# Reordering the state-space stage and the weight folding of an eight-layer model kernel

## The edit

The order of the loads changes, three short matmuls on zeros are put ahead of the first transposes, and the projection is written half by half. The taps read the projection in PSUM and not a padded copy in SBUF. The first butterfly of the up and gate weights becomes the sum of two products with `had` and `had_minus` on TensorE. Column scales no longer multiply the folded weights; they are per-partition scales of the Tanh and of the product behind it, in each feed-forward layer. The gates are computed by Tanh as (tanh(z/2) + 1), with the halves moved into other constants. The down weights' butterfly stays on GpSimd in pieces of half the width, and its product and scaling go to TensorE and VectorE inside the feed-forward layer, as does `wo_a`.

```diff
 def make_plan():
     plan += [("nT", 0, s) for s in range(HALVES)] + [("ssm", 0)]
-    plan += merged(onward(0, 0), onward(0, 1), 10, apart=True)
+    plan += [(name, 1, s) for name in ("stats", "norm") for s in range(HALVES)]
+    plan += [("fold_down", i) for i in range(HALVES)]
+    for stage in merged(onward(0, 0)[2:], onward(0, 1)[2:], 8, apart=True):
+        plan.append(stage)
+        if stage[:3] == ("hid", 1, 0) and stage[3] < HALVES:
+            plan.append(("fold_down", HALVES + stage[3]))
+        if stage == ("hid", 1, 1, 0):
+            plan.append(("wo_a",))
...
             TensorE
+                        for _ in range(3):
+                            nc.tensor.matmul(score[0].t[:, 0, :], rest[:, 0, 0:P], rest[:, 0, :], start=True, stop=True)
...
-                def fold_wide(w, k):
-                    b, src = score[1], (up_w, gate_w)[w][0]
-                    pe.wait_ge(*butterfly.at(("ug", w)))
-                    for n in range(2):
-                        last = nc.tensor.matmul(b.t[:, n, :], had[:, :], src[:, k, n * T:n * T + T], start=True, stop=True)
+                def fold_wide(i):
+                    w, k, n = folds[i]
+                    b, cols = fold_bank(i), slice(n * T, n * T + T)
+                    product(b.t[:, :], [(had[:, :], stage_ug[:, w, 0, cols]),
+                                        ((had, had_minus)[k][:, :], stage_ug[:, w, 1, cols])])\
...
             TensorE, ssm
+                        for c in range(CT):
+                            b, dst = conv_banks[c]
+                            last = product(dst[:, tokens(s)], [(ssm_in[:, k, c * P:c * P + P], nT[:, k, tokens(s)]) for k in range(DK)])
...
-                    for c in range(CT):
-                        to_heads(c)
-                        if c == 2:
-                            wo_a()
-                        if c >= 2:
-                            to_out(c - 2)
-                        if c in (1, 2):
-                            fold_wide(*folds[c])
-                    to_out(CT - 2)
-                    fold_wide(*folds[CT - 1])
-                    to_out(CT - 1)
-                    for i in range(2):
-                        fold_down(i)
+                    to_heads(0)
+                    to_heads(1)
+                    fold_wide(2)
+                    fold_wide(3)
+                    to_heads(2)
+                    to_out(0)
+                    fold_wide(4)
+                    to_heads(3)
+                    to_out(1)
+                    fold_wide(5)
+                    to_out(2)
+                    to_out(3)
+                    fold_wide(6)
+                    fold_wide(7)
...
             VectorE, ssm
-                        y, v = conv[:, c % 2, :], padded[c % 2]
-                        for k in range(TAPS - 1):
-                            last = nc.vector.scalar_tensor_tensor(y, v[:, k:k + T], conv_w[:, c, k:k + 1], y, ALU.mult, ALU.add)
+                        b, v = conv_banks[c]
+                        y = conv[:, c % 2, :]
+                        for k in range(TAPS - 2, -1, -1):
+                            d = TAPS - 1 - k
+                            last = nc.vector.scalar_tensor_tensor(y[:, d:], v[:, 0:T - d], conv_w[:, c, k:k + 1], y[:, d:],
+                                                                  ALU.mult, ALU.add)
...
-                    drain(b, nc.vector.tensor_scalar(z, b.t[0:SSM_HEADS, :], dt_b[:, :], None, op0=ALU.add))
-                    link(nc.vector.tensor_scalar(r, z, 0.0, None, op0=ALU.max))
-                    nc.vector.scalar_tensor_tensor(z, r, -2.0, z, ALU.mult, ALU.add).then_inc(*ssm_dve.next("z"))
+                    link(nc.vector.tensor_scalar(r, b.t[0:SSM_HEADS, :], dt_b[:, :], 0.0, op0=ALU.add, op1=ALU.max))
+                    nc.vector.scalar_tensor_tensor(z, r, -2.0, b.t[0:SSM_HEADS, :], ALU.mult, ALU.add).then_inc(*b.dve.next("dt"))
...
             VectorE, hid (and two Tanh of half the width on ScalarE, with scale=ff_scale[:, 1, ...])
+                    if MIXED[l] == "ffn":
+                        for c in range(2):
+                            ts = slice(c * H, c * H + H)
+                            last = nc.vector.scalar_tensor_tensor(hidden[s][:, 2 * j + c, :], b.t[:, 1, ts],
+                                                                  ff_scale[:, 0, 2 * j + c:2 * j + c + 1], gate[:, ts],
+                                                                  ALU.mult, ALU.mult)
...
             ScalarE, ssm
-                        nc.scalar.activation(padded[c % 2][:, TAPS - 1:], b.t[:, :], ACT.Copy)\
-                        nc.scalar.activation(sg[:, 2 * i:2 * i + 2, :], b.t[:, :, :], ACT.Sigmoid).then_inc(*b.act.next(("gates", i)))
+                        nc.scalar.activation(sg[:, 2 * i:2 * i + 2, :], b.t[:, :, :], ACT.Tanh, scale=0.5)\
+                    nc.scalar.activation(e, z, ACT.Exp, bias=dt_b[:, :]).then_inc(*ssm_act.next("e"))
+                    nc.scalar.activation(blank[:, :], values_[0][:, 0, 0, 0:1], ACT.Ln).then_inc(*ssm_act.next("table"))
...
             GpSimd, prepare
-                    pool.wait_ge(*fold_in.at("all"))
-                    for w in range(2):
-                        src, dst = stage_ug[:, w], (up_w, gate_w)[w][0]
-                        combine([src[:, k, :] for k in range(DK)], [dst[:, k, :] for k in range(DK)], ("ug", w))
                     pool.wait_ge(*down_in.at("all"))
                     src, dst = stage_down, down_w[0]
                     for bit in (1, 2, 4):
-                        a, b = (v.rearrange("p (a two b) d -> p two a (b d)", two=2, b=bit) for v in (src, dst))
-                        combine([a[:, 0], a[:, 1]], [b[:, 0], b[:, 1]], "down")
+                        for d in range(2):
+                            cols = slice(d * P, d * P + P)
+                            a, b = (v[:, :, cols].rearrange("p (a two b) d -> p two a b d", two=2, b=bit) for v in (src, dst))
+                            combine([a[:, 0], a[:, 1]], [b[:, 0], b[:, 1]], "down")
-                    for w, k in folds:
-                        pool.wait_ge(*score[1].act.at(("fold", w, k)))
-                        v = (up_w, gate_w)[w][0][:, k, :]
-                        alone(folded, "ug", nc.gpsimd.tensor_tensor, v, v, ff_scale[:, w, :], ALU.mult)
-                def scale_down():
...
             SyncE, loads in order: x half, ident, x half, ssm_in, vectors, then
-                fetch(fold_in, "all", whole([(stage_ug, "ff_ug"), (had, "had"), (ff_sign, "ff_sign"), (ff_scale, "ff_scale"),
-                                             (ff_out, "ff_out"), (mem_w, "mem_w")]))
+                fetch(ssm_gate_in, "all", whole([(ssm_gate, "ssm_gate")]))
                 fetch(down_in, "all", whole([(stage_down, "ff_down")]))
+                fetch(sign_in, "all", whole([(had, "had"), (ff_sign, "ff_sign"), (mem_w, "mem_w")])
+                      + [(ff_out[:, :], d["ff_out"][:, 0, :])])
+                fetch(fold_in, "all", whole([(stage_ug, "ff_ug")]))
+                fetch(late_in, "all", whole([(spread, "spread"), (ssm_out, "ssm_out")]))
+                sp.dma_start(ff_scale[:, :, :], d["ff_scale"][0:1, :, :].rearrange("o w (j p) -> p (o w) j", p=P),
+                             allow_slow_non_contiguous=True).then_inc(*scale_in.next("all", 16))
+                fetch(first_in, "all", whole([(loc_q, "loc_q"), (loc_kv, "loc_kv"), (loc_mem, "loc_mem")]))
```

More of the change, by code:

```diff
@@ L626, in wait_stacked @@
                 engine.wait_ge(*pool_stacked.at(l))
-        folds = [(w, k) for w in range(2) for k in range(DK)]
+        folds = [(w, k, n) for w in range(2) for k in range(DK) for n in range(2)]
         with nc.Block() as block:
@@ L878, in hid @@
                         else:
-                            pe.wait_ge(*folded.at("ug"))
+                            for u in range(len(folds) - 2, len(folds)):
+                                pe.wait_ge(*fold_bank(u).act.at(("fold", u)))
                             pe.wait_ge(*ring("nT", l, s).act.at(("nT", l, s)))
@@ L897, in down @@
                     if not i:
-                        pe.wait_ge(*folded.at("down"))
+                        pe.wait_ge(*down_folded.at("down"))
                     for t in range(HT):
@@ L952, in ssm, with to_dt @@
                             last.then_inc(*b.fill(("gates", c // 2), "act"))
[L953 to L956, removed]
+                    def to_dt(c):
+                        b = single[0]
+                        if c == 0:
+                            b.wait_free(pe)
                         pe.wait_ge(*ssm_x.at(c))
@@ L959, in ssm @@
                                                 start=c == 0, stop=c == CT - 1)
-                    last.then_inc(*b.fill("dt", "dve"))
-                    fold_wide(*folds[0])
-                    pe.wait_ge(*first_in.at("all"))
+                        if c == CT - 1:
+                            last.then_inc(*b.fill("dt", "dve"))
```

(100 more changed lines are left out.)

167 lines of the change are left out of this document (81 added, 86 removed).

## The computation

```python
def _L0_attn_a_ref(hidden_states, ...):              # state-space, INNER 512, 8 heads of 64
    projected = einsum('bld,cd->blc', hidden_states, in_proj_w)
    conv_out = silu(b + sum over 4 taps of w[:, k] * projected shifted by 3 - k tokens)
    gate = sigmoid(einsum('bld,cd->blc', hidden_states, gate_proj_w))
    X = conv_out.reshape(batch, seqlen, 8, 64)
    dt = softplus(einsum('blhp,hp->blh', X, dt_w) + dt_b)
    a = exp(dt[..., None] * -exp(A_log));  u = dt[..., None] * B * X
    s = scan of s = a * s + u over the tokens
    y = C * s + D * X
    return einsum('blc,dc->bld', y.reshape(batch, seqlen, INNER) * gate, out_proj_w)

def _L0_ffn_ref(x, SU_ug, SU_dp, Wscale_ug, Wscale_dp, W_up, W_gate, W_down):   # 256 -> 1024 -> 256
    x = fwht(x * SU_ug) / 64                          # Walsh-Hadamard transform over 256
    x_up = x @ W_up.T * (Wscale_ug[:1024] * 64)
    x_gate = x @ W_gate.T * (Wscale_ug[1024:] * 64)
    x = fwht(silu(x_gate) * x_up * SU_dp) / 64        # over 1024
    return x @ W_down.T * (Wscale_dp * 64)
```

## Where the time went without the edit

| | |
|---|---|
| time, median of 3 | 812.26 us |
| profiled execution: span of the slowest core | 809.5 us (cores 798.9 to 809.5) |
| busy in the span: PE, DVE, ACT, POOL | 649.0, 422.0, 283.8, 165.5 us |
| granted TensorE clock, 20 to 30, 30 to 40, 40 to 50 us | 1.00, 0.82, 0.50 |
| the same, 50 to 60, 60 to 70, 70 to 80, 80 to 90 us | 0.67, 0.50, 0.98, 1.00 |
| DMA engines' busy share, 10 to 40 us | 0.94 to 1.01 |
| DMA engines' busy share, 40 to 50 us | 0.09 |
| last channel block's gate product ends | 77.7 us |
| all DMA packets of the hardware queue | 24592 packets, 17.3% of 16 engines' span |

### One profiled run, no edit

The page is one execution under the profiler, slowest core; times in us unless marked ns, Lnnn a source line. Parts: engine busy times, 40 slices in busy tenths (PEclk is TensorE's granted clock), DMA queues, the critical chain, the costliest instruction groups (busy, mean ns, idle before and its releaser), DMA issues.

```text
span 809.5 us, 10562 instructions; the slowest of 8 cores (798.9 to 809.5 us)
## 1 busy us (share of the span) xinstructions
PE 649.0 (80%) x3964; PEld 374.3 (46%) x3964; DVE 422.0 (52%) x809; ACT 283.8 (35%) x449; POOL 165.5 (20%) x235
## 2 busy tenths in 40 slices
PE   4669798229999999966965979998996599844988
PEld 2216587102444448841433556645574144432556
DVE  3977525328988823456872442381222787444312
ACT  2362312003677771120643542044100067610610
POOL 1853703001345100120120131020001111230100
PEclk9857999555999999985997899979687599976999
DMA  8900001550010000084006005000200300144000
GB/s 257 326 10 1 0 1 21 66 59 2 2 56 3 2 2 1 0 162 74 2 2 78 2 2 65 14 2 11 50 0 11 49 2 3 24 53 43 3 1 13
DMA packets 25714, 29.86 MB, mean 37 GB/s; under 512 B 6216, under 2 KB 22088, under 8 KB 24896
## 3 DMA queue, kind: packets, MB, share of 16 engines
q1 hardware_dynamic: 24592, 26.70, 17.3%
q0 software_dynamic: 1072, 2.49, 1.9%
HBM read 14.68 MB, written 0.26 MB: 18 GB/s over the span
## 4 chain that ended last, share of the span: by engine, by line
PE 64%; DVE 14%; DMA 7%; SPq 4%; issue 4%; ACT 4%; POOL 2%; DVEq 0%; ACTq 0%; POOLq 0%
PE score L636 16%; PE pv L831 10%; PE score L807 9%; PE row L756 8%; PE row L636 7%; DVE peaks L1185 7%; DMA stacks<-part 6%; PE row L903 6%; SPq L617 4%; DVE exact L1275 2%; PE score L913 1%; PE row L842 1%; PE row L643 1%; PE score L978 1%; POOL stacks L1535 1%
## 5 line engine op out<-in xcount | busy, mean ns | idle before, releaser
L1185 DVE TENSOR_REDUCE peaks<-row 128x1 f32<-128x512 f32 (+3 forms) x352 | 201.8, 624 | 98.7 <-PE row L756 58.9
L1404 ACT ACTIVATE probs<-score 128x1024 f32<-128x1024 f32 (+1 forms) x168 | 165.2, 983 | 81.2 <-PE score L807 58.2
L756 PE MATMUL row<-stacks 96*128 96x512 bf16 (+3 forms) x352 | 124.8, 422 | 59.9 <-DMA stacks<-part 56.0
L636 PE MATMUL score<-nT,wide 128*128 128x256 f32 x432 | 111.3, 414 | 7.9 <-issue 4.9
L807 PE MATMUL score<-stacks 99*128 99x256 bf16 (+1 forms) x672 | 110.2, 281 | 1.6 <-DMA stacks<-peak_part 0.8
L831 PE MATMUL pv<-probs,values 128*17 128x256 f32 (+1 forms) x1344 | 103.7, 381 | 6.5 <-ACT oT L1425 5.1
L636 PEld LDWEIGHTS score<-nT,wide 128*128 128x128 f32 x432 | 86.9, 207 | 29.2 <-issue 17.3
L807 PEld LDWEIGHTS score<-stacks 99*128 99x128 bf16 x672 | 59.9, 101 | 56.9 <-issue 47.0
L756 PEld LDWEIGHTS row<-stacks 96*128 96x128 bf16 x352 | 36.1, 105 | 101.0 <-issue 49.3
L1535 POOL TENSOR_TENSOR peak_rest<-peak_rest,peak_part 8x128 f32<-8x128 f32 x44 | 18.3, 417 | 309.0 <-ACT peak_rest L1417 308.9
L1241 DVE SCALAR_TENSOR_TENSOR silu_g<-silu_g,score 128x512 f32<-128x512 f32 x28 | 19.3, 688 | 100.6 <-ACT silu_g L1434 100.6
(11 more groups left out here) (173 smaller groups left out, 767.5 us busy)
## 6 DMA issues: line engine op xcount, KB each, us to landing
stacks<-part SPq DMA_DIRECT2D x81, 128.0 KB
stacks<-peak_part SPq DMA_DIRECT2D x132, 2.0 KB
stacks<-in_ff_ug SPq DMA_DIRECT2D x1, 2048.0 KB, 10.4
stacks<-part POOLq DMA_DIRECT2D x15, 128.0 KB, 5.7
probs<-in_ff_scale SPq DMA_DIRECT2D x1, 1024.0 KB, 12.3
stacks<-in_ff_down SPq DMA_DIRECT2D x1, 1024.0 KB, 15.6
wide<-in_mod_in SPq DMA_DIRECT2D x1, 1024.0 KB, 13.0
wide<-in_mod_up SPq DMA_DIRECT2D x1, 1024.0 KB, 15.3
```

The source lines that it names most:

```text
L636: last = nc.tensor.matmul(dst, w, v, start=i == 0, stop=i == len(pairs) - 1)
L756: last = nc.tensor.matmul(b.t[:, 0:keys - k0], queries(l, s, g)[0:STACK, h, t * P:t * P + P], keys_of(l)[0:STACK, head_of_keys(kind, h), k ...
L1185: ins = nc.vector.tensor_reduce(peaks[:, m // 4 % 2, h % 4, t:t + 1], b.t[:, 0:keys], AX.X, ALU.max, negate=True)
L1404: nc.scalar.activation(probs[:, n % 2, :, q0:], b.t[:, :, :].rearrange("p a (b t) -> p (a b) t", b=2)[:, :, q0:], ACT.Exp, scale=(8.0 if M ...
```

## Forecast, written ahead of the run

TensorE was taken to bound the kernel from 87.43 us on, a dependent state-space chain before that. Gains of 14, 3 to 5, 4, 6 and 1 to 2 us, stated as 29 to 31, less 5, left 26: 786 us, range 776 to 797.

## Timing with the edit

Change in run time: -2.7%.

| | before | after |
|---|---|---|
| time, median | 812.26 us | 791.01 us (784.73 to 793.54) |
| ratio of after to before | | 0.9731, 95% interval 0.9676 to 0.9786 |
| profiled execution's own time | 809.81 us | 784.73 us |
| span of the slowest core | 809.5 us | 782.6 us |
| spans of all cores, median | 800.1 us | 776.1 us |

The changed kernel is 2.7% faster. TensorE is busy as long as before; VectorE is busy 17.4 us less and GpSimd 25.6 us less.

What follows compares the result with a forecast made beforehand.

Steps and rivals of the forecast that it cites:

- Taps, 14 us forecast: State-space stage: with taps reading PSUM, four blocks of 2.4 us, 9.6 us in place of 24.1 us, 14 us gained.
- Taps starting 3 to 5 us sooner: Before the taps: the projection's early first half and the dropped copies start the taps 3 to 5 us sooner.
- From the last tap's end to the loop: Taps to channel loop: dropping the add, the Sigmoid load and the wait for Ln's table cuts 14.7 to 10 to 11 us.
- Channel loop, 6 us: Channel loop: four unblocked blocks of 3.56 us need 14.3 us against 20.7 us, 6 us gained.
- From the loop's end to that matmul: Loop to first feed-forward matmul: 9.7 us become about 8 as the down weights' scaling leaves GpSimd, 1 to 2 us gained.
- Giving back 5 us: Feed-forward layer: it would start from the halved clock, with wo_a and the down folds inside it, costing 5 us.
- The sum: Whole front end: gains stated as 29 to 31 us, less 5 given back, leaving 26 us.
- The scale load in 4-byte elements: Loads: if its 2,048 pieces held later loads until after 90 us, the first SiLU would wait; time about 817 us.

## Afterwards

### Why the prediction was right, and which of its steps failed

The forecast was 786 us in a range of 776 to 797, and 791.01 was measured, from 812.26 before. The front end of the kernel, a dependent chain from the layer norm over the convolution taps, the step sizes and the channel loop to the first feed-forward matmul, was named as the place, and it is: that matmul comes 24.1 us sooner in the median core, and the median core's span is 24.0 us shorter. The main cause is the taps. VectorE's twelve tap operations had both inputs in SBUF and took 24.1 us together, those that ran wholly beside GpSimd's additions 2.8 us each; with one input in PSUM all twelve take 9.0 us, 0.75 us each. With only the taps put back into SBUF in the changed kernel, the first feed-forward matmul came 11.55 of the 24.1 us later and the median core's span was 7.5 us longer. By the slowest core, which the metric counts, this is not shown: that kernel's ratio to the kernel before was 0.9739 (0.9615 to 0.9863), the changed kernel's 0.9731.

The Trainium skill's page "SBUF — State Buffer" (section "Who interferes with whom") has the rule that a VectorE instruction with two SBUF inputs contends with a GpSimd instruction that reads SBUF, and one with at most one SBUF input does not, outside VectorE's two-port modes. The traces agree: a tap took 0.76 us with a PSUM input beside GpSimd, 2.8 us with both in SBUF beside it, and 0.78 us with both in SBUF when GpSimd was held back.

Point by point:

- **Taps, 14 us forecast: 15.1 us in the slowest cores (24.1 to 9.0), 14.85 us in the median core.** Right, in mechanism and size. But the gain is only kept because the step sizes behind the taps were rewritten too. With the tap change alone in the old kernel the last tap came 12.65 us sooner and the first feed-forward matmul only 4.7; the ratio was 0.9885 (0.9822 to 0.9948). The step-size operations, all in SBUF on 8 partitions, had slid under GpSimd's additions and took up to 2.71 us each in place of 0.68. The forecast had no term for this.
- **Taps starting 3 to 5 us sooner: failed, 1.2 us.** The step supposed that an early first half and dropped copies would pass straight through. On TensorE both halves' transposes stand ahead of the projection, and 20 matmul records of 256 columns ahead of the first complete block. Writing the projection whole brought the first tap 0.75 us sooner, and nothing at the first feed-forward matmul (2.3 us later): TensorE was busy without a gap up to the step sizes.
- **From the last tap's end to the loop, 4 us forecast: 3.95 us in the slowest cores (14.66 to 10.71), 4.3 us in the median core.** Right in size, but not for the reasons given. The forecast took it all from a dropped addition, a dropped Sigmoid table load and a wait for Ln's table (it counted three table loads there; the old kernel has four, the changed one three). With the first butterfly on GpSimd again and all of these edits kept, the stretch took 13.7 us in the median core, against 10.36 in the changed kernel and 14.66 in the old one. So 3.3 of the 4.3 us hang on the first butterfly having left GpSimd: 1.7 in VectorE's operations, 1.6 in the product that spreads the step sizes, which ran at a lower granted clock. The edits that the forecast names were not run one by one.
- **Channel loop, 6 us: failed, 3.2 us in the slowest cores (20.7 to 17.5), and it did not matter by itself.** The step counted four blocks of 3.56 us; the third and fourth waited for small matmuls behind folds. With those matmuls moved ahead the loop took 14.2 us, and the first feed-forward matmul stayed where it was (62.6 against 62.85 us): from 39 us on TensorE alone sets the pace. From the loop's end to that matmul 0.5 us was gained (9.73 to 9.25), where 1 to 2 were forecast.
- **Giving back 5 us: too much, 0.65 us** from the first feed-forward matmul to the first transfer of queries and keys into their stacks, behind that layer, in the median core (46.95 to 47.6 us). The clock was forecast to be halved when that layer starts; in the changed kernel every core shows 1.00 from 50 us on, and TensorE had been busy without a gap there from 40 us on.
- **The sum.** The terms given add up to 28 to 31 us, not 29 to 31, and less 5 they leave 23 to 26; the forecast took the upper end. That the front gave 24 us is in part luck: the start of the taps and the loop fell 2 to 4 and 3 us short, and almost nothing had to be given back.
- **The scale load in 4-byte elements as the way to a slower kernel: not so.** The hardware queue carries 1,920 packets more (24592 to 26512), most of them probably this load's, and issuing the load behind it took 13.3 us on SyncE's queue:

```profile
10.16 0.58 SPq L1748 DMA_DIRECT2D ff_scale<-in_ff_scale  x1
10.79 13.30 SPq L1724 DMA_DIRECT2D small<-in_loc_q  x1
```

  The scales were used at 54.56 us without a wait, and that next load is first needed at 110 us.

The measured median lies 5 us above the forecast although the front gave 24 of 26 us. The metric is the slowest of eight cores, and that core was 6.6 us above the median core in one execution and 14.4 and 13.9 us above it in two others (784.73, 793.54 and 791.01 us at median spans of 776.0, 777.0 and 775.0 us). In those executions it had the lowest or nearly the lowest granted clock (0.876, 0.871, 0.868, where most cores show 0.883 or more). The old kernel scatters as much: its slowest core was 9.4 us above the median core in its profiled execution, and 3.5 to 15.7 us in 17 later ones.

What stays open: with the taps back in SBUF the first feed-forward matmul came 11.55 us later, with the butterfly back on GpSimd 2.85 us later; the rest of the 24.1 us is not split further. And putting the first butterfly back on GpSimd cost these 2.85 us, yet the median core's span is 771.2 to 772.5 us there, some 4 us less than the changed kernel, and its ratio to the kernel before is 0.9567 (0.9504 to 0.9629), below the changed kernel's 0.9731 (0.9676 to 0.9786). The two were measured in different sessions, each beside the kernel before. That this part of the change is worth anything is thus not shown, and it may cost time.

About 3 us of the 4 lie between the first transfer into the query and key stacks and the first row scores, the products of queries with keys (41.15 to 37.85 us), whose code is the same. Two other variants of the changed kernel, the one with the projection written whole and the one with the small matmuls moved ahead, also ended at 770 us, with a first feed-forward matmul at best 0.25 us earlier. From that matmul to the end the changed kernel takes 713.25 us, its four variants 704.95 to 709.0, the one with the taps in SBUF among them, which is why 11.55 us at the matmul are 7.5 at the end. The code there is equal, and no run tells the cause.

### What to carry to other kernels

Before a VectorE operation is moved or shortened, look at what GpSimd does beside it, and at how many of its inputs are in SBUF: if both are, try reading one from PSUM, which here brought a tap from 2.8 to 0.75 us. Then ask what will slide under GpSimd's work next: here the tap change alone kept 4.7 of 12.65 us. And when a loop gets gaps, look at the chain of waits before reordering it: here TensorE was busy from end to end, and closing gaps of 3.3 us moved the next layer by 0.25 us.

### What the runs showed of the hardware

- A VectorE operation on only 8 partitions is slowed beside GpSimd as one on 128 is: 2.71 us in place of 0.68. So is a TENSOR_SCALAR with one SBUF input: 2.62 us in place of 0.41. The Trainium skill's page "SBUF — State Buffer" (section "Who interferes with whom") counts `tensor_scalar` among the operations that can take the shared ports in a two-port mode, which fits.
- The slowed operation takes on the period of GpSimd's: 1.71 us beside 512-column pieces of 1.60 to 1.66 us, 2.79 us beside 1024-column pieces of 2.81 us. Smaller pieces on GpSimd made the wait shorter, and no rarer: each tap beside them waited in both cases.
- GpSimd pays as well: its 1024-column addition took 2.81 us beside taps in SBUF (16.87/6) and 2.47 us beside taps in PSUM (9.86/4); its 512-column addition took 1.60 us (6.40/4) and 1.35 us (5.41/4).
